# Scan layer of a four-layer kernel: who adds the scan directions, who makes the scan input, and in which order the features lie

## The chip, the cores and the metric

The kernel runs on one core of one Trainium2 chip. The metric is the time of one execution in microseconds (us), as the device reports it. The engines are TensorE (PE: matmuls, and PEld for its weight loads), VectorE (DVE), ScalarE (ACT), GpSimd (POOL) and SyncE (SP), which issues the DMAs here. They run beside each other and wait for each other by semaphores.

## The reference, cut to what matters

The input is (B, H, W, C) = (8, 16, 16, 64) in float32. Four layers follow each other, each as x = x + layer(group_norm(x)): a convolution, a memory whose weights are learnt over 16 steps, an attention, and the scan layer. The change is in the last one alone:

```python
feat = x @ in_w + in_b
inp, og, fg = jnp.split(feat, 3, axis=-1)
inp, og, lam = silu(inp), sigmoid(og), sigmoid(fg)
inp_o = einsum('...hd,...he->...hde', 1.0 - lam, inp)   # 128 channels
s_h = bidir_scan(inp_f, lam_f)          # h_t = lam_t * h_(t-1) + inp_t along axis 0
s_w = bidir_scan(inp_w, lam_w)          # the same along axis 1
out = einsum('...hde,...hd->...he', s_h + s_w, og)
out = layer_norm(out) * gamma + beta
return out @ out_w + out_b
```

Each bidir_scan is a forward and a backward scan, added. The layer calls the first three axes of x H, W and B, though they hold images, rows and columns. In the kernel's names, which this text uses, the scans therefore run along b (the 8 images) and along h (the 16 rows).

## The kernel before, in words

All data stay on the chip. In the scan layer the 128 partitions are the 128 channels, and the free axis has the 2048 positions (8 images of 16 x 16). `xn`, the normalised input, has 64 channels of images 0 to 3 on partitions 0 to 63 and those of images 4 to 7 on partitions 64 to 127.

**Features (PE, `feature`, L1286).** For each chunk n of two images (512 columns) one matmul makes feature 0 (forget) into PSUM bank n and one makes feature 1 (input) into bank 4 + n; feature 2 (output gate) follows later into banks 0 to 3. All are float32, which the profile counts as two matmul instructions (passes) each. They read `xn` straight on, in (b, h, w) order.

**ACT (L529).** For each chunk: `lam` = sigmoid of feature 0, written into sequences of 16 rows with one separator ahead (buffer order b, w, 1+h, through `seq_w`); `sig_i` = sigmoid of feature 1; `rest` = sigmoid(-feature 0) = 1 - lam; and lam once more in image sequences, `lam_b` (order w, h, 1+b, through `seq_b`). Then it copies the scan input into image sequences (`inp_b`) and makes the output gate `og`.

**DVE (L917 to L962)** makes `silu` of each chunk, scans each chunk along h forward into `sw` and backward into `rw` (544 elements each), then scans along b in four chunks by columns (`NWC`, 576 elements each) into `fb` and `rb`. It adds the last two of the four image chunks, multiplies the sums by the gate (`gate_chunk`), and at the end reduces the squares, scales, and adds the residual of the lower half.

**POOL (L370)** makes the scan input `rest * silu` of each chunk, adds `rw` to `sw` for each of the four chunks and `rb` to `fb` for the first two image chunks.

**PE (L1311)** clears banks 4 to 7, then adds through an identity matmul the summed h scans (16 matmuls of 128 columns) and the summed image scans (4 of 512) into these banks. When all four gate chunks are done, 16 output matmuls follow, 8 for the upper half of every image (q = 0) and 8 for the lower half (q = 1). ACT squares them and takes the roots.

`keep_warm` puts bf16 matmuls of zeros (512 columns) between the work of PE. Each engine does its instructions in the order written; semaphores alone join them.

Of the kernel before, what the change touches and what calls it, by code (L numbers as in the profile page):

```python
# [72 lines left out]
def conv_attn_scan_kernel(nc, xs_d, band_d, const_d, param_d, out_d):  # L73
    ctx = ExitStack()
    with ctx:
# [162 lines left out]
        rest = kbd  # L238
        forget_neg = sb("forget_neg", [P, 1])
# [17 lines left out]
        def seqs_b(buf, wc):  # L257

            n = W // NWC * H * (B + 1)
            return buf[:, wc * n:(wc + 1) * n]  # L260
# [26 lines left out]
        def _(pool):  # L287
# [81 lines left out]

            def scan_input(n):  # L370

                pool.wait_ge(sem("silu"), n + 1)
                pool.wait_ge(sem("lam_ready"), 2 * n + 2)
                pool.tensor_tensor(seq_w(inp, 2 * n, 2 * n + 2), bhw(rest)[:, 2 * n:2 * n + 2], bhw(silu)[:, 2 * n:2 * n + 2],
                                   ALU.mult).then_inc(sem("inp_ready"), 1)

            def both_along_h(n):
                cols = slice(2 * n * ROW, 2 * (n + 1) * ROW)
                pool.wait_ge(sem("scan_w"), n + 1)
                pool.tensor_tensor(sw[:, cols], sw[:, cols], rw[:, cols], ALU.add).then_inc(sem("pool_sum"), 1)  # L380

            for n in range(3):
                scan_input(n)
            both_along_h(0)
            scan_input(3)
            for n in range(1, 4):
                both_along_h(n)

            for wc in range(NWC - 2):
                pool.wait_ge(sem("scan_b"), wc + 1)  # L390
                pool.tensor_tensor(seqs_b(fb, wc), seqs_b(fb, wc), seqs_b(rb, wc), ALU.add).then_inc(sem("pool_sum"), 1)
# [6 lines left out]
        def _(act):  # L398
# [130 lines left out]
            for n in range(4):  # L529

                act.wait_ge(sem("feat_done"), 2 * n + 1)
                act.activation(seq_w(lam, 2 * n, 2 * n + 2), bhw(ps[:, n, :], 2), ACT.Sigmoid, bias=par("scan_b")[:, 0:1])\
# [6 lines left out]
                act.activation(rest[:, n * BANK:(n + 1) * BANK], ps[:, n, :], ACT.Sigmoid, scale=-1.0, bias=forget_neg[:, :])\  # L539
                   .then_inc(sem("lam_ready"), 1)  # L540
                act.activation(seq_b(lam_b, n), bhw(ps[:, n, :], 2), ACT.Sigmoid, bias=par("scan_b")[:, 0:1])\
                   .then_inc(sem("lam_b"), 1)
            for n in range(4):
                act.wait_ge(sem("inp_ready"), n + 1)
                act.activation(seq_b(inp_b, n), seq_w(inp, 2 * n, 2 * n + 2), ACT.Copy).then_inc(sem("inp_b"), 1)
# [21 lines left out]
        def _(dve):  # L567
# [340 lines left out]
            dve.tensor_scalar(forget_neg[:, :], par("scan_b")[:, 0:1], -1.0, None, ALU.mult)  # L908
# [13 lines left out]

            def scan_along_h(n):
                rows = slice(2 * n * ROW, 2 * (n + 1) * ROW)
                dve.wait_ge(sem("lam_ready"), 2 * n + 1)
                dve.wait_ge(sem("inp_ready"), n + 1)
                dve.tensor_tensor_scan(sw[:, rows], lam[:, rows], inp[:, rows], 0.0, ALU.mult, ALU.add)
                dve.tensor_tensor_scan(rw[:, rows][:, ::-1], lam[:, rows][:, ::-1], inp[:, rows][:, ::-1], 0.0, ALU.mult, ALU.add)\  # L928
                   .then_inc(sem("scan_w"), 1)

            for n in range(4):
# [4 lines left out]
            dve.wait_ge(sem("lam_b"), 4)  # L936
            dve.wait_ge(sem("inp_b"), 4)
            for wc in range(NWC):

                f, r, la, x = (seqs_b(buf, wc) for buf in (fb, rb, lam_b, inp_b))  # L940
                dve.tensor_tensor_scan(f, la, x, 0.0, ALU.mult, ALU.add)
                dve.tensor_tensor_scan(r[:, ::-1], la[:, ::-1], x[:, ::-1], 0.0, ALU.mult, ALU.add).then_inc(sem("scan_b"), 1)  # L942
            dve.wait_ge(sem("scan_b"), NWC)
# [5 lines left out]
            for q in range(2):  # L949
                for n in (2 * q, 2 * q + 1):  # L950
                    dve.wait_ge(sem("ysq"), n + 1)
                    dve.tensor_reduce(yv[:, 4 * n:4 * n + 4], ysq[:, n * 4 * C:(n + 1) * 4 * C].rearrange("p (i c) -> p i c", c=C),
                                      AX_X, ALU.add).then_inc(sem("yvar"), 1)
# [5 lines left out]
                dve.tensor_tensor(o, pr, rstd, ALU.mult).then_inc(sem("scaled_out"), 1)  # L959

# [5 lines left out]
        def _(pe):  # L966
# [319 lines left out]
            def feature(f, n, bank):  # L1286
                bh, half = n // 2, n % 2
                pe.matmul(ps[:, bank, :], par("scan_w")[64 * bh:64 * bh + 64, f * P:(f + 1) * P],
                          xn[64 * bh:64 * bh + 64, half * BANK:(half + 1) * BANK], start=True, stop=True).then_inc(sem("feat_done"), 1)
# [21 lines left out]
            n = W // NWC  # L1311
            for wc in range(NWC):
                pe.matmul(ps[:, 4 + wc, :], zero_bf[:, 0:P], zero_bf[:, :], start=True, stop=False)
            for bp in range(B // 2):
                pe.wait_ge(sem("pool_sum"), bp + 1)
                for wc in range(NWC):
                    pe.matmul(ps[:, 4 + wc, bp * BANK // 4:(bp + 1) * BANK // 4], ident,
                              sw[:, :].rearrange("p (b w s) -> p b w s", b=B, w=W)[:, 2 * bp:2 * bp + 2, wc * n:(wc + 1) * n, 1:],
                              start=False, stop=False)
            for wc in range(NWC):  # L1320
                if wc < NWC - 2:
                    pe.wait_ge(sem("pool_sum"), B // 2 + wc + 1)
                else:
                    pe.wait_ge(sem("sb_ready"), wc - (NWC - 2) + 1)
                pe.matmul(ps[:, 4 + wc, :], ident, seqs_b(fb, wc).rearrange("p (n s) -> p s n", s=B + 1)[:, 1:, :],
                          start=False, stop=True).then_inc(sem("sum_done"), 1)

            pe.wait_ge(sem("og_ready"), 4)
            pe.wait_ge(sem("tot_ready"), NWC)
            for q in range(2):  # L1330
# [5 lines left out]


# [107 lines left out]
```

## Time and profile before

| | us |
|---|---|
| median of 3 runs (lowest, highest) | 475.97 (475.49, 477.18) |
| span of the profiled execution, first to last instruction | 475.5 |
| PE busy over the span | 400.5 (84%) |
| DVE busy | 325.3 (68%) |
| POOL busy | 174.9 (37%) |
| ACT busy | 147.1 (31%) |
| mean granted TensorE clock | 0.816 |

The trace gives each instruction's start and duration in us from the span's start. A matmul's end is modelled, so the distance between the starts of two passes that follow each other says more than a duration. Instructions of DVE and ACT overlap slightly, and the distance of starts is again what one costs. The scan layer's features start at 421.5 us.

### The profile page before, as it was taken

To read this page: it belongs to the slowest core of one execution; us is meant where nothing else is said; L and a number is where in the kernel's file an instruction comes from. 1 tells how busy PE (TensorE), PEld (TensorE's weight loads), DVE (VectorE), ACT (ScalarE), POOL (GpSimd) and SP (SyncE) were. 2 spreads that over 40 slices of the span, in tenths; PEclk is the share of its full clock that TensorE was granted. 3 is DMA by queue.
4 is the path that set the end of the run, shared out by engine and by line. 5 is a ranking of instruction groups with operands and counts; after the bars stand their busy time and mean duration, and the time that the engine had idled before them with its cause. 6 is when DMAs were issued, how large, how long until landed. Compare 5 with 4: busy or idle time off the path is not lost.

```text
span 475.5 us, 6565 instructions
## 1 busy us (share of the span) xinstructions
PE 400.5 (84%) x2229; PEld 306.7 (65%) x2229; DVE 325.3 (68%) x562; ACT 147.1 (31%) x371; POOL 174.9 (37%) x216
## 2 busy tenths in 40 slices
PE   8888999889988988988988988988897748687564
PEld 3334898777877878877878868878733726342414
DVE  1455457677668567668567577577656998969983
ACT  2035433044134044134134134134041117158301
POOL 8000235256246146246236236236001604718611
PEclk9999858788779588779779679779799598897857
DMA  6000000000000000000000000000000000000001
GB/s 260 0 1 1 0 1 0 0 0 0 0 0 0 0 0 0 0 0 0 0 0 0 0 0 0 0 0 0 0 1 1 0 1 0 1 1 1 0 0 44
DMA packets 873, 3.73 MB, mean 8 GB/s; under 512 B 96, under 2 KB 96, under 8 KB 864
## 3 DMA queue, kind: packets, MB, share of 16 engines
q1 hardware_dynamic: 864, 3.62, 2.0%
q8 instruction: 5, 0.08, 0.1%
q14 instruction: 4, 0.03, 0.0%
HBM read 3.09 MB, written 0.52 MB: 8 GB/s over the span
## 4 chain that ended last, share of the span: by engine, by line
PE 59%; DVE 25%; issue 8%; ACT 7%; DVEq 0%; POOL 0%; ACTq 0%; POOLq 0%
PE ps L1090 14%; PE ps L1109 12%; PE ps L1099 7%; PE ps L1188 5%; DVE z_s L738 4%; PE ps L1114 3%; PE ps L991 2%; PE ps L1096 2%; PE ps L1176 2%; DVE arena_att L847 2%; PE ps L1026 2%; DVE rb L942 2%; DVE arena_att L854 1%; PE ps L1046 1%; DVE arena_att L928 1%
## 5 line engine op out<-in xcount | busy, mean ns | idle before, releaser
L307 POOL COPY k_now<-kbd 128x128 f32 x16 | 4.9, 304 | 180.4 <-PE ps L1188 135.4
L316 POOL TENSOR_TENSOR arena_mem<-arena_mem,keep_now 128x512 f32<-128x512 f32 x48 | 50.2, 1059 | 8.3 <-DVE arena_mem L759 8.2
L1090 PE MATMUL ps<-rbd,arena_mem 128*128 128x32 f32 x128 | 22.4, 327 | 28.0 <-DVE rbd L777 28.0
L1109 PE MATMUL ps<-arena_mem,u_tok 128*128 128x256 f32 x128 | 43.8, 451 | 0.0
L971 PE MATMUL ps<-zero 128*128 128x512 bf16 x140 | 37.9, 420 | 5.2 <-DVE uf L877 2.5
L1090 PEld LDWEIGHTS ps<-rbd,arena_mem 128*128 128x128 f32 x128 | 21.0, 248 | 31.1 <-issue 31.1
L450 ACT ACTIVATE act_u<-ps 128x128 f32<-128x128 f32 x32 | 8.9, 277 | 90.9 <-PE ps L1114 89.9
L759 DVE TENSOR_TENSOR arena_mem<-ps,arena_mem 128x512 f32<-128x512 f32 x48 | 33.0, 688 | 3.2 <-PE ps L1109 1.6
L718 DVE TENSOR_TENSOR ps<-ps,eta_e 128x512 f32<-128x512 f32 x48 | 33.1, 690 | 0.2 <-PE ps L1080 0.2
L1090 PE MATMUL ps<-act_u,arena_mem 128*128 128x32 f32 x256 | 32.8, 273 | 0.0
L1090 PEld LDWEIGHTS ps<-act_u,arena_mem 128*128 128x128 f32 x256 | 32.8, 200 | 0.0
L485 ACT ACTIVATE dz_tok<-ps 128x256 f32<-128x256 f32 x16 | 6.1, 383 | 84.3 <-PE ps L1099 84.3
L971 PEld LDWEIGHTS ps<-zero 128*128 128x128 bf16 x140 | 14.0, 107 | 26.8 <-issue 11.9
L1099 PE MATMUL ps<-const_sb,arena_mem 128*128 128x128 f32 x192 | 30.8, 285 | 0.0
L1090 PE MATMUL ps<-dz,arena_mem 128*128 128x32 f32 x128 | 30.2, 400 | 0.2
L1090 PEld LDWEIGHTS ps<-dz,arena_mem 128*128 128x128 f32 x128 | 28.5, 328 | 1.4 <-DVE dz L784 0.5
L465 ACT ACTIVATE arena_mem<-ps 128x512 f32<-128x512 f32 x48 | 28.8, 601 | 1.4 <-PE ps L1099 1.4
L1188 PEld LDWEIGHTS ps<-dz_tok,arena_mem 128*128 128x128 f32 x128 | 27.0, 290 | 2.8
L1109 PEld LDWEIGHTS ps<-arena_mem,u_tok 128*128 128x128 f32 x128 | 27.2, 238 | 2.0
L1109 PE MATMUL ps<-arena_mem,dz_tok 128*128 128x256 f32 x64 | 27.6, 526 | 0.0
L1188 PE MATMUL ps<-dz_tok,arena_mem 128*128 128x128 f32 x128 | 25.2, 363 | 0.0
L749 DVE SCALAR_TENSOR_TENSOR arena_mem<-ps,lrn,const_sb 128x512 f32<-128x512 f32 x32 | 24.0, 750 | 0.5
(284 smaller groups left out, 919.0 us busy)
## 6 DMA issues: line engine op xcount, KB each, us to landing
const_sb<-const SPq DMA_DIRECT2D x1, 931.5 KB, 5.3
param_sb<-param SPq DMA_DIRECT2D x1, 809.5 KB, 8.4
arena_conv<-band SPq DMA_DIRECT2D x1, 768.0 KB, 6.8
xs_sb<-xs SPq DMA_DIRECT2D x1, 512.0 KB, 3.4
out<-xh SPq DMA_DIRECT2D x2, 256.0 KB, 2.1
```

The lines of the kernel that those rows point to most:

```text
L316: pool.tensor_tensor(qe[:, m, :].rearrange("p (b d) -> p b d", b=8), we[:, m, :].rearrange("p (b d) -> p b d", b=8), keep_now[:, 0:8].unsq ...
L465: act.activation(wd[:, m, :], ps[:, bank, :], ACT.Copy).then_inc(sem(cp), 1)
L718: dve.tensor_tensor(v, v, eta_e[:, bass.ts(t, 8)].unsqueeze(2).broadcast_to([P, 8, C]), ALU.mult)\
L738: dve.scalar_tensor_tensor(z_s2[:, i, :], z_sq[:, i, :], 1.0 / (3.0 * GC), z_s1[:, i, :], ALU.add, ALU.mult)\
L749: dve.scalar_tensor_tensor(out[:, :].rearrange("p (j n) -> p j n", j=J), ps[:, 7, col:col + P].unsqueeze(1).broadcast_to([P, J, P]), scale ...
L759: dve.tensor_tensor(we[:, m, :], ps[:, m, :], qe[:, m, :], ALU.add).then_inc(sem(done), 1)
L971: pe.matmul(ps[:, bank, :], zero_bf[:, 0:P], zero_bf[:, :], start=True, stop=True)
L1090: mm = pe.matmul(ps[:, bank, col + 32 * j:col + 32 * j + 32], w[:, P * j:P * j + P], x[:, 32 * j:32 * j + 32], start=start, stop=True, ski ...
L1099: return pe.transpose(ps[:, bank, col:col + P], x, ident)
L1109: return pe.matmul(ps[:, m, cols], left, right[:, cols], start=False, stop=False, skip_group_check=True)
L1114: mm = pe.matmul(ps[:, 4, 32 * j:32 * j + 32], w10[:, P * j:P * j + P], kbd[:, bass.ds(t * P + 32 * j, 32)], start=True, stop=True)
L1188: mm = pe.matmul(ps[:, 3, P * j:P * j + P], k_fbd[:, P * j:P * j + P], dz_tok[:, 0, :], start=False, stop=False, skip_group_check=True)
```

## The change

The diff, without the lines that only follow from it:

```diff
-        rest = kbd
-        forget_neg = sb("forget_neg", [P, 1])
-        NWC = 4
-        def seq_w(buf, lo, hi):
-            return buf[:, :].rearrange("p (b w s) -> p b s w", w=W, s=H + 1)[:, lo:hi, 1:H + 1, :]
+        NHC = 4
+        HC = H // NHC
+        def seq_h(buf, n):
+            return buf[:, :].rearrange("p (n s) -> p n s", s=H + 1)[:, 2 * n * W:2 * (n + 1) * W, 1:H + 1]
         def seq_b(buf, n):
-            return buf[:, :].rearrange("p (w h s) -> p s h w", w=W, h=H)[:, 1 + 2 * n:3 + 2 * n]
+            return buf[:, :].rearrange("p (h w s) -> p s w h", w=W, h=H)[:, 1 + 2 * n:3 + 2 * n]
...
@@ gpsimd
-            def scan_input(n):
-                pool.wait_ge(sem("silu"), n + 1)
-                pool.wait_ge(sem("lam_ready"), 2 * n + 2)
-                pool.tensor_tensor(seq_w(inp, 2 * n, 2 * n + 2), bhw(rest)[...], bhw(silu)[...], ALU.mult)
-            def both_along_h(n): ...   # sw = sw + rw
-            for wc in range(NWC - 2): ...   # fb = fb + rb
...
@@ scalar
+            def forget_rows(n):
...
-                act.activation(seq_w(lam, 2 * n, 2 * n + 2), bhw(ps[:, n, :], 2), ACT.Sigmoid, ...)
+                act.activation(seq_h(lam, n), ps[:, n, :].rearrange("p (n h) -> p n h", h=H), ACT.Sigmoid, ...)
...
-                act.activation(rest[:, n * BANK:(n + 1) * BANK], ps[:, n, :], ACT.Sigmoid, scale=-1.0, bias=forget_neg[:, :])
...
+            def input_by_image(n):
+                act.wait_ge(sem("inp_ready"), n + 1)
+                act.activation(seq_b(inp_b, n), seq_h(inp, n).rearrange("p (b w) h -> p b w h", b=2), ACT.Copy)
             for n in range(4):
-                act.wait_ge(sem("inp_ready"), n + 1)
-                act.activation(seq_b(inp_b, n), seq_w(inp, 2 * n, 2 * n + 2), ACT.Copy)
+                forget_rows(n)
+                if n:
+                    input_by_image(n - 1)
+            input_by_image(3)
...
             for n in range(4):
-                if n == 3:
+                if n == 2:
                     root(0)
...
@@ vector
-            dve.tensor_scalar(forget_neg[:, :], par("scan_b")[:, 0:1], -1.0, None, ALU.mult)
...
+            def scan_input(n):
+                dve.wait_ge(sem("lam_ready"), n + 1)
+                dve.wait_ge(sem("silu"), n + 1)
+                dve.scalar_tensor_tensor(seq_h(inp, n), seq_h(lam, n), 1.0, cols_h(silu, n), ALU.subtract, ALU.mult, reverse0=True)
...
-            for n in range(4):
-                silu_chunk(n)
-                if n:
-                    scan_along_h(n - 1)
-            scan_along_h(3)
+            silu_chunk(0)
+            scan_input(0)
+            for n in range(4):
+                if n < 3:
+                    silu_chunk(n + 1)
+                    scan_input(n + 1)
+                scan_along_h(n)
             dve.wait_ge(sem("lam_b"), 4)
             dve.wait_ge(sem("inp_b"), 4)
...
-            for wc in range(NWC - 2, NWC):
-                dve.tensor_tensor(seqs_b(fb, wc), seqs_b(fb, wc), seqs_b(rb, wc), ALU.add).then_inc(sem("sb_ready"), 1)
-            for wc in range(NWC):
-                gate_chunk(wc)
...
+            scan_along_b(0)
+            scan_along_b(1)
+            gate_chunk(0)
+            scan_along_b(2)
+            gate_chunk(1)
+            scan_along_b(3)
+            gate_chunk(2)
+            square_sums_of(0)
+            square_sums_of(1)
+            gate_chunk(3)
+            scaled_rows(0)
+            square_sums_of(2)
+            square_sums_of(3)
+            scaled_rows(1)
...
@@ tensor
             def feature(f, n, bank):
+                x = xn[64 * bh:64 * bh + 64, half * BANK:(half + 1) * BANK]
+                if f < 2:
+                    x = x.rearrange("p (b h w) -> p b w h", b=2, h=H)
...
-            for bp in range(B // 2):
-                pe.wait_ge(sem("pool_sum"), bp + 1)
-                for wc in range(NWC):
-                    pe.matmul(ps[:, 4 + wc, bp * BANK // 4:(bp + 1) * BANK // 4], ident,
-                              sw[:, :].rearrange("p (b w s) -> p b w s", b=B, w=W)[:, 2 * bp:2 * bp + 2, wc * n:(wc + 1) * n, 1:], ...)
+            def add_along_h(buf, bp):
+                for hc in range(NHC):
+                    pe.matmul(ps[:, 4 + hc, bp * BANK // 4:(bp + 1) * BANK // 4], ident,
+                              buf[:, :].rearrange("p (b w s) -> p b s w", b=B, w=W)[:, 2 * bp:2 * bp + 2, 1 + hc * HC:1 + (hc + 1) * HC, :], ...)
+            def add_along_b(buf, hc, last):
+                return pe.matmul(ps[:, 4 + hc, :], ident, seqs_b(buf, hc).rearrange("p (n s) -> p s n", s=B + 1)[:, 1:, :], ...)
+            def out_rows(q):
+                pe.wait_ge(sem("tot_ready"), 2 * q + 2)
+                for b in range(B): ...   # the output matmuls of one half, as before
+            for bp in range(B // 2):
+                pe.wait_ge(sem("scan_h"), 2 * bp + 1)
+                add_along_h(sw, bp)
+                pe.wait_ge(sem("scan_h"), 2 * bp + 2)
+                add_along_h(rw, bp)
+            pe.wait_ge(sem("og_ready"), 4)
+            for hc in range(NHC):
+                pe.wait_ge(sem("scan_b"), 2 * hc + 1)
+                add_along_b(fb, hc, False)
+                pe.wait_ge(sem("scan_b"), 2 * hc + 2)
+                add_along_b(rb, hc, True).then_inc(sem("sum_done"), 1)
+                if hc == 2:
+                    out_rows(0)
+            out_rows(1)
```

In words: forward and backward scans are no longer added by POOL and DVE; PE adds both, each through its own identity matmul. The scan input is one DVE operation on lam and silu, (1 - lam) * silu, so the second sigmoid and POOL's product go. Features 0 and 1 are made in (b, w, h) order, so that lam and the input lie along h as the scans along h read them; the moving operand of these matmuls now steps through `xn`. The image scans are chunked by rows (four rows of every image) instead of columns, so the first two chunks hold the upper half of every image, and its output matmuls come ahead of the last chunk's sum. The output-gate features and the residual are as before.

## Rows read from the trace of the kernel before

**Rows 1.** Chain that ended last, behind 400 us: shares by line; start us, length us, what.

```profile
by line: DVE rb L942 11.1%; issue 10.4%; DVE arena_att L928 7.6%; DVE arena_conv L941 6.6%; PE ps L1333 6.6%; DVE uf L877 6.3%; DVE hf L883 5.8%; DVE arena_mem L927 5.6%; PE ps L1325 5.3%; ACT arena_mem L532 2.2%; DVE silu_ex L920 1.9%; DVE
...
463.65 0.14 issue
```

**Rows 2.** Timeline of DVE, 418 to 476: start us, us, engine line op out<-in xcount.

```profile
427.99 1.28 DVE L927 TENSOR_TENSOR_SCAN arena_mem<-arena_mem 128x544 f32<-128x544 f32 x1
429.19 2.30 DVE L928 TENSOR_TENSOR_SCAN arena_att<-arena_mem 128x544 f32<-128x544 f32 x1
...
435.48 0.72 DVE L920 SCALAR_TENSOR_TENSOR silu_ex<-ps,param_sb,vbd 128x512 f32<-128x512 f32 x1
...
439.99 2.36 DVE L927 TENSOR_TENSOR_SCAN arena_mem<-arena_mem 128x544 f32<-128x544 f32 x1
...
455.44 1.32 DVE L941 TENSOR_TENSOR_SCAN arena_conv<-arena_att 128x576 f32<-128x576 f32 x1
456.69 1.32 DVE L942 TENSOR_TENSOR_SCAN rb<-arena_att 128x576 f32<-128x576 f32 x1
458.05 1.43 DVE L945 TENSOR_TENSOR arena_conv<-arena_conv,rb 128x576 f32<-128x576 f32 x2
```

**Rows 3.** Timeline of POOL, 418 to 476.

```profile
425.20 1.28 POOL L374 TENSOR_TENSOR arena_mem<-kbd,silu_ex 128x512 f32<-128x512 f32 x1 [8.85 <-DVE silu_ex L920]
...
438.88 4.59 POOL L380 TENSOR_TENSOR arena_mem<-arena_mem,arena_att 128x544 f32<-128x544 f32 x2
```

**Rows 4.** Windows: stretch, length, busy us (instructions) of PE, PEld, DVE, ACT, POOL; PEclk; DMA.

```profile
427.00:430.00 3.00, 1.16 (x4) 0.29 (x2) 2.67 (x3) 3.00 (x5) 1.84 (x1) 1.00 0.01 3
430.00:431.00 1.00, 0.08 (x1) 0.00 (x0) 1.00 (x1) 1.00 (x3) 0.35 (x1) 0.79 0.00 0
448.00:463.00 15.00, 8.94 (x11) 2.45 (x10) 13.38 (x13) 0.00 (x0) 4.72 (x2) 0.50 0.00 0
```

**Rows 5.** Timeline of ACT, 418 to 476.

```profile
422.76 1.12 ACT L532 ACTIVATE arena_mem<-ps,param_sb 128x512 f32<-128x512 f32 x1 [1.84 <-PE ps L1288]
423.68 0.65 ACT L537 ACTIVATE vbd<-ps,param_sb 128x512 f32<-128x512 f32 x1
424.22 0.69 ACT L539 ACTIVATE kbd<-ps,forget_neg 128x512 f32<-128x512 f32 x1
```

**Rows 6.** Timeline of PE, 418 to 476, then single passes from four narrow windows.

```profile
418.55 1.07 PE L1277 MATMUL ps<-const_sb,xc 128*128 128x128 f32 x8
...
420.36 1.25 PE L971 MATMUL ps<-zero 128*128 128x512 bf16 x5
421.54 5.58 PE L1288 MATMUL ps<-xn,param_sb 64*128 64x512 f32 x18
...
433.91 3.60 PE L971 MATMUL ps<-zero 128*128 128x512 bf16 x8
...
422.07 0.59 PE L1288 MATMUL ps<-xn,param_sb 64*128 64x512 f32 x1
...
422.50 0.59 PE L1288 MATMUL ps<-xn,param_sb 64*128 64x512 f32 x1
...
459.94 1.09 PE L1325 MATMUL ps<-arena_conv,const_sb 128*128 128x512 f32 x1
...
460.85 1.09 PE L1325 MATMUL ps<-arena_conv,const_sb 128*128 128x512 f32 x1
```

**Rows 7.** Groups of DVE's instructions by line: xcount | busy us, mean ns | idle before.

```profile
L809 DVE TENSOR_REDUCE wms<-arena_mem 128x128 f32<-128x1024 f32 x1 | 1.9, 1902 | 0.0
...
L816 DVE TENSOR_REDUCE wms<-arena_mem 128x64 f32<-128x512 f32 x1 | 1.1, 1054 | 0.0
```

**Rows 8.** Timeline of all engines, 468 to 474.

```profile
469.70 0.38 ACT L561 ACTIVATE qt<-ps 128x256 f32<-128x256 f32 x1 [0.32 <-PE ps L1333]
470.26 0.73 DVE L952 TENSOR_REDUCE yv<-qt 128x4 f32<-128x256 f32 x2
...
472.32 0.69 DVE L962 TENSOR_TENSOR xh<-xh,arena_mem 128x512 f32<-128x512 f32 x1
```

More of the change, by code:

```diff
@@ L368, in _ @@
             separators(inp_b, B)
-            def scan_input(n):
-                pool.wait_ge(sem("silu"), n + 1)
-                pool.wait_ge(sem("lam_ready"), 2 * n + 2)
[L374 to L391, printed above, removed]
             pool.wait_ge(sem("scaled_out"), 1)
@@ L528, in _ @@
             act.wait_ge(sem("pool_set"), POOL_SET["scan"])
-            for n in range(4):
+            def forget_rows(n):
                 act.wait_ge(sem("feat_done"), 2 * n + 1)
-                act.activation(seq_w(lam, 2 * n, 2 * n + 2), bhw(ps[:, n, :], 2), ACT.Sigmoid, bias=par("scan_b")[:, 0:1])\
+                act.activation(seq_h(lam, n), ps[:, n, :].rearrange("p (n h) -> p n h", h=H), ACT.Sigmoid, bias=par("scan_b")[:, 0:1])\
                    .then_inc(sem("lam_ready"), 1)
@@ L538, in _ @@
                    .then_inc(sem("sig_ready"), 1)
[L539 to L542, printed above, removed]
+                act.activation(seq_b(lam_b, n), ps[:, n, :].rearrange("p (b w h) -> p b w h", b=2, w=W), ACT.Sigmoid,
+                               bias=par("scan_b")[:, 0:1]).then_inc(sem("lam_b"), 1)
+            def input_by_image(n):
+                act.wait_ge(sem("inp_ready"), n + 1)
+                act.activation(seq_b(inp_b, n), seq_h(inp, n).rearrange("p (b w) h -> p b w h", b=2), ACT.Copy).then_inc(sem("inp_b"), 1)
             for n in range(4):
-                act.wait_ge(sem("inp_ready"), n + 1)
-                act.activation(seq_b(inp_b, n), seq_w(inp, 2 * n, 2 * n + 2), ACT.Copy).then_inc(sem("inp_b"), 1)
+                forget_rows(n)
+                if n:
+                    input_by_image(n - 1)
+            input_by_image(3)
             for n in range(4):
@@ L921, in silu_chunk @@
                    .then_inc(sem("silu"), 1)
+            def scan_input(n):
+                dve.wait_ge(sem("lam_ready"), n + 1)
+                dve.wait_ge(sem("silu"), n + 1)
+                dve.scalar_tensor_tensor(seq_h(inp, n), seq_h(lam, n), 1.0, cols_h(silu, n), ALU.subtract, ALU.mult, reverse0=True)\
+                   .then_inc(sem("inp_ready"), 1)
             def scan_along_h(n):
                 rows = slice(2 * n * ROW, 2 * (n + 1) * ROW)
-                dve.wait_ge(sem("lam_ready"), 2 * n + 1)
@@ L926, in scan_along_h @@
                 dve.wait_ge(sem("inp_ready"), n + 1)
-                dve.tensor_tensor_scan(sw[:, rows], lam[:, rows], inp[:, rows], 0.0, ALU.mult, ALU.add)
+                dve.tensor_tensor_scan(sw[:, rows], lam[:, rows], inp[:, rows], 0.0, ALU.mult, ALU.add).then_inc(sem("scan_h"), 1)
                 dve.tensor_tensor_scan(rw[:, rows][:, ::-1], lam[:, rows][:, ::-1], inp[:, rows][:, ::-1], 0.0, ALU.mult, ALU.add)\
-                   .then_inc(sem("scan_w"), 1)
-            for n in range(4):
-                silu_chunk(n)
-                if n:
-                    scan_along_h(n - 1)
@@ L946, in _, with scan_along_b @@
-            for wc in range(NWC):
-                gate_chunk(wc)
[L949 to L953, printed above, removed]
+                   .then_inc(sem("scan_h"), 1)
+            def scan_along_b(hc):
+                f, r, la, x = (seqs_b(buf, hc) for buf in (fb, rb, lam_b, inp_b))
+                dve.tensor_tensor_scan(f, la, x, 0.0, ALU.mult, ALU.add).then_inc(sem("scan_b"), 1)
+                dve.tensor_tensor_scan(r[:, ::-1], la[:, ::-1], x[:, ::-1], 0.0, ALU.mult, ALU.add).then_inc(sem("scan_b"), 1)
@@ L1287, in feature @@
                 bh, half = n // 2, n % 2
-                pe.matmul(ps[:, bank, :], par("scan_w")[64 * bh:64 * bh + 64, f * P:(f + 1) * P],
-                          xn[64 * bh:64 * bh + 64, half * BANK:(half + 1) * BANK], start=True, stop=True).then_inc(sem("feat_done"), 1)
+                x = xn[64 * bh:64 * bh + 64, half * BANK:(half + 1) * BANK]
+                if f < 2:
+                    x = x.rearrange("p (b h w) -> p b w h", b=2, h=H)
+                pe.matmul(ps[:, bank, :], par("scan_w")[64 * bh:64 * bh + 64, f * P:(f + 1) * P], x, start=True, stop=True)\
+                  .then_inc(sem("feat_done"), 1)
             for n in range(4):
@@ L1308, in _ @@
             keep_warm(4, 4)
[L1311 to L1330 removed]
+            for hc in range(NHC):
+                pe.matmul(ps[:, 4 + hc, :], zero_bf[:, 0:P], zero_bf[:, :], start=True, stop=False)
+            def add_along_h(buf, bp):
+                for hc in range(NHC):
+                    pe.matmul(ps[:, 4 + hc, bp * BANK // 4:(bp + 1) * BANK // 4], ident,
+                              buf[:, :].rearrange("p (b w s) -> p b s w", b=B, w=W)[:, 2 * bp:2 * bp + 2, 1 + hc * HC:1 + (hc + 1) * HC, :],
+                              start=False, stop=False)
+            def add_along_b(buf, hc, last):
+                return pe.matmul(ps[:, 4 + hc, :], ident, seqs_b(buf, hc).rearrange("p (n s) -> p s n", s=B + 1)[:, 1:, :],
+                                 start=False, stop=last)
+            def out_rows(q):
+                pe.wait_ge(sem("tot_ready"), 2 * q + 2)
                 for b in range(B):
@@ L1335, in _ @@
                         mm.then_inc(sem("out_mm"), 1)
+            for bp in range(B // 2):
[4 more added lines that the diff above has]
+            pe.wait_ge(sem("og_ready"), 4)
+            for hc in range(NHC):
+                pe.wait_ge(sem("scan_b"), 2 * hc + 1)
[5 more added lines that the diff above has]
+            out_rows(1)
 def _constants():
```

30 lines of the change are left out of this document (16 added, 14 removed).

## The prediction, made before the result was known

> **What bounds the kernel now.** I read the chain of waits of the last stage first, then the timelines of VectorE (DVE), GpSimd (POOL), ScalarE (ACT) and TensorE (PE) over it, then single matmul passes and the granted clock. The change touches only what starts at 421 us; the 421 us before it stay.
>
> Behind 400 us the chain's largest items in this stage are DVE's scans (L942, L928, L941, L927: 30.9% together), then PE's output matmuls (L1333) and identity sums of the image scans (L1325) [rows 1]: it runs over DVE to the last scan, then over PE, the last gate, PE again and a short tail. DVE goes from scan to scan between 428.0 and 458.0. But they don't cost what they could: a forward scan of 544 takes 1.28 us (427.99), the same scan 2.30 in reverse; and it isn't the direction, since a reverse scan takes 1.32 with POOL at rest (456.69) and a forward one 2.36 beside a POOL addition (439.99) [rows 2, 3]. POOL's operations take 2.3 us each beside scans and 1.28 alone (425.20). So nine POOL operations (three of the four scan inputs, four h sums, two image sums) each hold DVE up by about 1.03 us: 9.3 us of those 30.
>
> PE had time: between 448 and 463 us it is busy 8.9 of 15 us, at a granted clock of 0.50 (1.2 GHz); until 430 it had 1.00 (2.4 GHz) [rows 4].
>
> **The change part by part: DVE, ACT, POOL.** POOL's ten operations and DVE's two additions of 576 (1.43 us together) go, and with them the 9.3 us. DVE gets four scan inputs of 512 elements. The trace has no such operation (SBUF only, rows of 16 in 17); the nearest are the silu chunk, 0.72, and half the pair at L945, 0.72 for 576; gapped rows of 16 are no step from element to element, so 0.65 from start to start, the 0.72 less the overlap of 0.08 that the scans show; above, POOL's own 1.28 for the product alone. Four at 0.65 are 2.6 us. A wait of DVE on its own result costs some 0.03 (the scan's end at 458.01 to 458.05). A scan costs 1.20 (544; 427.99 to 429.19) or 1.25 (576; 455.44 to 456.69) from start to start.
>
> ACT loses the 1-lam sigmoid (four of some 0.55 from start to start) and writes lam in rows instead of at a step of 17: 0.55 instead of 0.92, the difference between L537 and L532 [rows 5]. Its copies of the input (like lam at a step, some 0.95) move in between. Behind a copy waits the next lam; the copy of n-1 needs a scan input that is over 2 us old by then, so nothing waits, but for the last copy, behind which only the output gates stand, which are wanted 15 us later. The bias of 1-lam (one tiny DVE operation) goes too: under 0.1.
>
> If PE followed at once, DVE would do silu and input 0 from 424.3, 1 by 427.7, and then 2.4 for each pair of scans and 1.4 for each silu with its input: image scans from 440.1, and these take 2.5 us a chunk instead of 1.25 + 2.35.
>
> **PE is where I expect the gain to go.** All adding moves to it: 32 matmuls of 128 columns instead of 16, 8 of 512 instead of 4; an fp32 matmul is two passes. And the way they read changes: the h sums now step 17 elements (68 B) from column to column, where they read runs of 16; the image sums step 9 (36 B) as before; the features of lam and input step 16 (64 B), where they read straight on.
>
> What does such a pass cost? At the full clock a contiguous pass of 512 takes 0.43 us (422.07 to 422.50), one of 128 (1.07 - 0.27)/7 = 0.113, if the last outlasts its turn like one of 512, by 0.16 [rows 6]. The only strided passes are those of L1325, 0.91 us (459.94 to 460.85), all at half clock, where twice 0.43 would be 0.86. So the step takes longer than the halved array needs, and if it is the reading that limits, the full clock doesn't help. DVE says the same of SBUF: a reduction with a step of 64 elements, in the memory layer, goes from 1.054 us for 512 to 1.902 for 1024, 1.66 ns an element [rows 7], where L945 reads 576 straight on in 0.72, 1.25 ns with its fixed part; 512 x 1.66 is 0.85. And ACT takes 1.7 times as long to write at a step [rows 5]. Bounds for a strided pass of 512 at full clock: 0.43 from below (contiguous; nothing suggests less), 0.91 from above. I take 0.88, midway between DVE's 0.85 and the 0.91 of PE's own row: that row is the nearest, but at half clock some of its 0.91 may be the array's; a pass of 128 is a quarter and 0.005 more, 0.225.
>
> The Trainium skill (SBUF — State Buffer, Door 1: The DMA port swizzle) says that SBUF has 16-byte lines and that an access which goes to a new line each time pays for it. All three steps do so. By it the sum is the one below; it gives no price, and no run here shows it for PE at full clock.
>
> Now the path, with 0.88 (0.85 and 0.91 in brackets):
> - Features start at 421.54 as before. The second input feature is the fourth on its half of the rows: 421.54 + 0.1 (the first pass gives way after 0.53) + 8 x 0.88 + 0.16 (what a pass of 0.59 outlasts its 0.43) = 428.85. Its sigmoid (0.69) ends at 429.6 and silu 1 starts; silu and input 1, scans 0, silu and input 2, scans 1: 1.4 + 2.4 + 1.4 + 2.4; silu 3 runs 437.2 to 437.9 (437.7; 438.1). Before: 436.2.
> - PE waits for silu 3, then eight bf16 fillers of (1.25 - 0.38)/4 = 0.217 and 0.1: 439.75. Clock: before, the grant fell within 430 to 431, when PE had worked 1.16 of the last 3 us; now PE is hardly idle there, so I count 2.4 GHz [rows 4, 6].
> - 64 passes of 128 at 0.225: 14.4, to 454.15. The last scan along h ends by 443.5: PE waits for none.
> - Image sums 0 to 2: 12 passes of 0.88, 10.55, to 464.7. DVE stands at gate 0 until sum 0 is done (457.9); the scans of row chunks 2 and 3 are queued behind it and gate 1, but end at 461.1 and 464.6, ahead of PE's need (463 and 466.5).
> - Output rows of the upper half, which move ahead of image sum 3: 16 passes of 0.113, 1.8, to 466.5; their squares, sums and scaling lie beside PE's next work. Image sum 3: 3.5, to 470.0.
> - 0.2 to the gate (the 0.16 and a wait), 0.7 for it: 470.95. Lower half: 0.14 + 15 x 0.113 + 0.27 = 2.1, to 473.05 [rows 1, 6].
> - Tail: square 0.38, sum 0.41, two waits, and 2.02 from the last sum (470.99) to the end of the last addition (473.01): 2.86, to 475.9 (474.9; 477.1) [rows 8].
>
> Before, that end was 473.01. So +2.9 us (+1.9; +4.1). The out DMA behind it stays. The span was 475.5, the median of the runs 475.97: the 0.5 outside stays too. **Forecast: 475.97 + 2.9 = 478.9 us**, 477.9 to 480.1 by the price of a pass. What hid the DVE gain is PE as bound: from 439.75 it has 32 us of work in a row, where DVE's two pairs of h scans (4.8), eight image scans (10.0) and gates (2.6) are 17.4.
>
> **Rivals.** (1) Not slower: strided passes go with the clock, so 0.455 at 2.4 GHz, half of the row's 0.91. Then features cost what they did, silu 3 ends at 434.6, the sums along h are done at 444.0 (436.4 + 64 x 0.119), and DVE leads again: image scans 0 and 1 to 445.1, gate 0 at 446.1 behind its sum, then 2.5 and 0.6 a chunk; gate 3 done at 454.6, output 2.1, tail 2.85: end 459.55, 13.5 us sooner, 462.5. For it: passes that read straight on do so: the bf16 ones of 512, all the same work, take 0.217 from start to start at 1.00, and 8 take 3.60 at half clock (433.91) [rows 6]. Against: the 0.91 is over the 0.86 that the clock alone gives, and the DVE rows. It decides below a price: between 0.85 and 0.91 the end moves 2.2 us, 39 us per us of a pass, so it breaks even with before at 0.85 - 1.9/39 = 0.80 us: under that the change is not slower.
> The Trainium skill (TensorE: Matmul & The Clock Gate, Part 1: The HAM clock gate) has back-to-back matmuls start N/2.4 ns apart when warm, N/1.2 when cold, with no word of a step. [...]
> (2) The features aren't slowed (64 rows in two halves that overlap, 18 passes in 5.58 us [rows 6]), only the sums: silu 3 ends at 434.6, 3.3 us sooner: 475.6, no change. Against: each half reads its own 64 partitions at the same step.
> (3) The change doesn't free the scans: if the reverse ones stay at 2.3 without POOL, scans 0 and 1 put silu 3 back by 2.06: 481.0. Against: the 1.32 at 456.69.
>
> **How the numbers follow.** Forecast 0.62, (1) 0.19, something between (1) and before, a pass at 0.6 to 0.8, 0.06, (2) 0.09, (3) 0.04. A measurement of this kernel tells about 0.3% (1.4 us) from no change. Faster: (1), the between and a third of (2): 0.28. Slower: 0.53 of the forecast, which at its lower price is just past the line, and (3): 0.57. Within: 0.15. The forecast's own range is 476.5 to 481.5; with (1), whose chance is as large as what may be left out, it is 462 to 481.5.
>
> **What would show it.** The image sum's pass at a granted clock of 1.00: 0.85 to 0.91 from start to start, or near 0.45. The h sum's pass: 0.22 or 0.12. PE without idle time from 440 to 470, DVE waiting at gate 0 for PE for some 9 us; or DVE full and PE waiting for scans. Every scan at 1.28 to 1.33. The first silu at 426 or 424. The forecast is wrong if the chain of waits still runs over DVE from 440 to 455, or if the grant falls to 0.50 while PE adds.

## The result, and the profile after

| | before | after |
|---|---|---|
| median (lowest to highest), us | 475.96 (468.61 to 477.55), 20 runs | 481.18 (475.2 to 484.12), 20 runs |
| span of the profiled execution | 475.5 | 478.7 |
| PE busy, mean granted clock | 400.5, 0.816 | 414.8, 0.841 |
| DVE, POOL, ACT busy | 325.3, 174.9, 147.1 | 316.5, 152.9, 143.7 |

The changed kernel is slower: 1.0117 times the time before, 95% interval 1.0078 to 1.0155, or +5.6 us where +2.9 was forecast (the medians lie 5.2 apart). (Ratios here leave out executions more than 1.5% above the fastest one of the same kernel.)

DVE after, its timeline from the first silu to the end (start us, us, line, operation; idle time before it in brackets):

```profile
426.29 0.75 DVE L903 SCALAR_TENSOR_TENSOR silu_ex<-ps,param_sb,vbd 128x512 f32<-128x512 f32 x1 [3.16 <-ACT vbd L517]
427.15 0.69 DVE L910 SCALAR_TENSOR_TENSOR arena_mem<-arena_mem,silu_ex 128x512 f32<-128x512 f32 x1
...
432.33 1.27 DVE L917 TENSOR_TENSOR_SCAN arena_att<-arena_mem 128x544 f32<-128x544 f32 x1
...
437.34 0.73 DVE L903 SCALAR_TENSOR_TENSOR silu_ex<-ps,param_sb,vbd 128x512 f32<-128x512 f32 x1
...
447.29 1.33 DVE L924 TENSOR_TENSOR_SCAN rb<-arena_att 128x576 f32<-128x576 f32 x1
457.84 0.69 DVE L825 TENSOR_TENSOR arena_conv<-ps,uf 128x512 f32<-128x512 f32 x1 [9.23 <-PE ps L1326]
...
475.55 0.69 DVE L964 TENSOR_TENSOR xh<-xh,arena_mem 128x512 f32<-128x512 f32 x1
```

The reverse scan that took 2.30 beside POOL [rows 2] takes 1.27, and DVE is through two image chunks at 448.6. Then it stands for 9.23 us at gate 0, which waits for PE's image sums (L1326). The last addition, which ended at 473.01 [rows 8], ends at 476.24.

PE after, its timeline:

```profile
421.79 10.62 PE L1293 MATMUL ps<-xn,param_sb 64*128 64x512 f32 x20
433.64 1.12 PE L1293 MATMUL ps<-xn,param_sb 64*128 64x512 f32 x2 [1.23 <-ACT arena_att L519]
434.70 1.90 PE L973 MATMUL ps<-zero 128*128 128x512 bf16 x8
...
439.87 1.92 PE L1321 MATMUL ps<-arena_mem,const_sb 128*128 128x128 f32 x8
441.61 1.94 PE L1321 MATMUL ps<-arena_att,const_sb 128*128 128x128 f32 x8
...
453.92 2.00 PE L1326 MATMUL ps<-arena_conv,const_sb 128*128 128x512 f32 x2
455.73 2.00 PE L1326 MATMUL ps<-rb,const_sb 128*128 128x512 f32 x2
...
464.84 1.97 PE L1333 MATMUL ps<-cm,arena_conv 128*128 128x128 f32 x16
...
471.30 2.05 PE L1333 MATMUL ps<-cm,arena_conv 128*128 128x128 f32 x16 [0.86 <-DVE arena_conv L825]
```

Eight passes of the h sums start every 1.75 us (0.22 each), two of the image sums every 1.82 (0.91 each). PE has no idle time between 439.87 and the end of image sum 3. The chain that ended last now runs over PE there, where it ran over DVE's scans (start us, us, what):

```profile
440.03 14.06 PE ps L1321 x64
454.09 10.92 PE ps L1326 x12
```

The windows of the same kernel (length, busy us of PE, PEld, DVE, ACT, POOL; granted clock):

```profile
427.00:430.00 3.00, 3.00 (x10) 1.39 (x7) 1.07 (x3) 1.97 (x4) 0.00 (x0) 0.62 0.00 0
...
440.00:450.00 10.00, 10.00 (x48) 9.37 (x47) 8.62 (x8) 3.46 (x5) 0.00 (x0) 1.00 0.00 0
450.00:460.00 10.00, 10.00 (x26) 5.13 (x25) 2.16 (x3) 0.00 (x0) 0.00 (x0) 1.00 0.00 0
460.00:470.00 10.00, 10.00 (x26) 3.45 (x24) 5.78 (x7) 1.07 (x3) 0.00 (x0) 1.00 0.01 2
```

The image sums run at a granted clock of 1.00, where before had 0.50 [rows 4], and a pass of 512 costs the same 0.91 us [rows 6].

Below, the stage is the time from the start of the first feature to the end of DVE's program, 0.03 us before the end of the span: 53.92 us in the profiled execution of before, 56.90 in that of after. The difference, 2.98, is the forecast's; the timed runs say nearly twice as much. So there were two questions: is it the reading at a step, and where is the other half?

### The profile page after: what moved, and what is told of

Its sections match the earlier page's. It is cut to its first block, busy times and chain, and to the rows that moved or that the text cites. A ratio compares the mean times of both kernels' runs of the same rounds, so it can differ in the third digit from the quotient of the medians.

```text
span 478.7 us, 6628 instructions
## 1 busy us (share of the span) xinstructions
PE 414.8 (87%) x2269; PEld 314.9 (66%) x2269; DVE 316.5 (66%) x563; ACT 143.7 (30%) x367; POOL 152.9 (32%) x206
## 4 chain that ended last, share of the span: by engine, by line
PE 66%; DVE 21%; issue 7%; ACT 5%; DVEq 0%; POOL 0%; ACTq 0%; POOLq 0%
PE ps L1092 15%; PE ps L1111 12%; PE ps L1101 7%; PE ps L1190 4%; DVE z_s L724 4%; PE ps L1326 3%; PE ps L1321 3%; PE ps L1116 3%; PE ps L993 2%; PE ps L1098 2%; PE ps L1178 2%; DVE arena_att L831 2%; PE ps L1028 2%; PE ps L1293 1%; PE ps L973 1%
## 5 line engine op out<-in xcount | busy, mean ns | idle before, releaser
L1092 PE MATMUL ps<-rbd,arena_mem 128*128 128x32 f32 x128 | 23.8, 341 | 28.0 <-DVE rbd L763 28.0
L1092 PEld LDWEIGHTS ps<-rbd,arena_mem 128*128 128x128 f32 x128 | 22.4, 263 | 31.1 <-issue 31.1
L973 PE MATMUL ps<-zero 128*128 128x512 bf16 x140 | 35.7, 402 | 7.3 <-DVE uf L861 2.5
L973 PEld LDWEIGHTS ps<-zero 128*128 128x128 bf16 x140 | 13.5, 103 | 26.5 <-issue 6.8
L1190 PEld LDWEIGHTS ps<-dz_tok,arena_mem 128*128 128x128 f32 x128 | 26.0, 281 | 2.8
```

Of the source, the lines that this page charges most:

```text
L973: pe.matmul(ps[:, bank, :], zero_bf[:, 0:P], zero_bf[:, :], start=True, stop=True)
L1092: mm = pe.matmul(ps[:, bank, col + 32 * j:col + 32 * j + 32], w[:, P * j:P * j + P], x[:, 32 * j:32 * j + 32], start=start, stop=True, ski ...
L1190: mm = pe.matmul(ps[:, 3, P * j:P * j + P], k_fbd[:, P * j:P * j + P], dz_tok[:, 0, :], start=False, stop=False, skip_group_check=True)
```

## The experiments

**1. Reading at a step, taken away.** `step_in_psum` is the changed kernel with all three kinds of matmuls reading SBUF straight on; the other order is made by the address that they write in PSUM. The number of matmuls stays.

```diff
...
-                    x = x.rearrange("p (b h w) -> p b w h", b=2, h=H)
+                    out = ps[:, bank, :].rearrange("p (b w h) -> p b h w", b=2, w=W)
...
-                    pe.matmul(ps[:, 4 + hc, bp * BANK // 4:(bp + 1) * BANK // 4], ident,
-                              buf[...].rearrange("p (b w s) -> p b s w", ...)[:, 2 * bp:2 * bp + 2, 1 + hc * HC:1 + (hc + 1) * HC, :],
+                    pe.matmul(ps[:, 4 + hc, ...].rearrange("p (b h w) -> p b w h", b=2, h=HC), ident,
+                              buf[...].rearrange("p (b w s) -> p b s w", ...)[:, 2 * bp:2 * bp + 2, :, 1 + hc * HC:1 + (hc + 1) * HC],
...
-                return pe.matmul(ps[:, 4 + hc, :], ident, seqs_b(buf, hc).rearrange("p (n s) -> p s n", s=B + 1)[:, 1:, :],
+                return pe.matmul(ps[:, 4 + hc, :].rearrange("p (s n) -> p n s", s=B), ident,
+                                 seqs_b(buf, hc).rearrange("p (n s) -> p n s", s=B + 1)[:, :, 1:],
```

(In the h and image sums the pattern of the buffer keeps its own order, sequence by sequence.) `sums_straight` does this for the h sums and image sums alone, `features_straight` for the features alone.

> The changed kernel, but every matmul of the features, the h sums and the image sums reads SBUF straight on and writes PSUM at the step instead. Same count, same columns, same results. Theory R (a step in what PE reads from SBUF costs a pass 0.91 us per 512 columns whatever the clock): passes fall to 0.43 (512) and 0.113 (128), PE stops being the bound, stage about 40 to 41 us, time about 13 us under the kernel before. Rival N (PE is the bound by the number of added matmuls, whichever way they read): stage 56 to 57, time as the changed kernel. Rival P (the step costs as much when it lies in PSUM): stage 56 to 57 too, with passes of 0.91.

> The changed kernel with the step moved to PSUM for the h sums and image sums alone; the features read at a step. Theory R: 32 h-sum matmuls take 7.2 us instead of 14.1, image sums 0.86 each instead of 1.82, DVE's scans become the bound: stage about 43 us, time about 10.5 us under the kernel before. Rival N: no change against the changed kernel (56.9).

> The changed kernel with the step moved to PSUM for the features alone; the sums read at a step as in the changed kernel. Theory R: the first silu about 2 us sooner, silu 3 and with it PE's additions 3.3 us sooner, stage 53.6, time within 1 us of the kernel before. Rival N: no change against the changed kernel (stage 56.9).

`before_again`, the kernel before unchanged, ran beside them:

> The kernel before, unchanged, for a second trace. In the first traces the scan stage (first feature to the end of the span) took 53.9 us before and 56.9 after, +3.0, but the medians of the runs differ by 5.2 us. Theory C (the clock's grant lies otherwise in other executions): the stage of before is shorter than 53.9 here, by 1 to 3 us, with the output matmuls at a granted clock of 1.00 instead of 0.50. Theory D (the traces are typical, the rest is spread ahead of the stage): 53.9 within 0.3 us.

| kernel | median us (runs) | ratio to before | stage in its trace |
|---|---|---|---|
| before, beside them | 474.12 (19) | | |
| before_again | 476.13 (10) | 1.0044 (0.9998 to 1.0090) | 53.91 |
| step_in_psum | 466.91 (4, from 459.24 to 469.31) | medians: 0.985 | 43.75 |
| sums_straight | 466.92 (4) | 0.9831 (0.9763 to 0.9900) | 45.20 |
| features_straight | 478.75 (10) | 1.0085 (1.0049 to 1.0121) | 57.84 |

PE of `step_in_psum`, timeline:

```profile
429.85 2.07 PE L1294 MATMUL ps<-xn,param_sb 64*128 64x512 f32 x2 [1.81 <-ACT arena_att L519]
431.85 3.60 PE L973 MATMUL ps<-zero 128*128 128x512 bf16 x8
...
438.73 1.15 PE L1322 MATMUL ps<-arena_mem,const_sb 128*128 128x128 f32 x8
439.72 1.15 PE L1322 MATMUL ps<-arena_att,const_sb 128*128 128x128 f32 x8
...
446.64 1.02 PE L1327 MATMUL ps<-arena_conv,const_sb 128*128 128x512 f32 x2
447.50 1.02 PE L1327 MATMUL ps<-rb,const_sb 128*128 128x512 f32 x2
```

A pass of 128 now takes 0.99/8 = 0.124 us instead of 0.22, one of 512 takes 0.43 instead of 0.91. The same number of matmuls is cheap, so the price of the change is the reading and not the adding. The stage falls by 13.15 us, less than expected: the sums along h start at 438.73, although silu 3 ends at 434.28. PE is busy from 429.85 on, at a granted clock of 0.53 until 437, and the eight zero matmuls alone take 3.60 us (1.90 in after). `sums_straight` misses its 43 us in the same way: its eight take 2.88, and its sums along h start at 438.82.

`features_straight` missed by more. Its silu 3 ends 3.0 us sooner after the first feature, as expected (3.3), but PE, windows and timeline:

```profile
424.00:427.40 3.40, 1.37 (x3) 0.29 (x2) 3.29 (x4) 3.40 (x6) 0.00 (x0) 1.00 0.00 0
427.40:434.00 6.60, 6.42 (x11) 2.04 (x12) 6.38 (x9) 5.10 (x8) 0.00 (x0) 0.50 0.00 0
```

```profile
429.58 3.60 PE L973 MATMUL ps<-zero 128*128 128x512 bf16 x8
...
467.88 3.35 PE L1334 MATMUL ps<-cm,arena_conv 128*128 128x128 f32 x16 [0.85 <-DVE arena_conv L825]
```

PE, sooner done with the features, idles, works at a granted 0.50 afterwards, and the fillers eat the gain: the sums along h start 17.71 us after the first feature, in after 18.08. And the last output matmuls take 3.35 us instead of 2.05, at a granted 0.56 (468 to 471.3). So the price of the fillers depends on the grant, and both matter to the end.

**2. The fillers, moved.** `fillers_early` is `step_in_psum` with other places for the zero matmuls: eight ahead of the third output-gate feature and six ahead of the fourth, where PE waits for lam, instead of eight ahead of the fourth and four behind silu 3.

```diff
-                if n == 3:
+                if n == 2:
                     pe.wait_ge(sem("silu"), 2)
                     keep_warm(4, 8)
+                if n == 3:
+                    keep_warm(4, 6)
...
             pe.wait_ge(sem("silu"), 4)
-            keep_warm(4, 4)
```

> The changed kernel with all steps moved to PSUM, and the zero matmuls moved: 8 ahead of the third output-gate feature, where PE idled 1.8 us in the run step_in_psum, 6 ahead of the fourth, none behind silu 3. Theory R with fillers on the path: in step_in_psum the grant fell to 0.50 at 430 and the fillers at that clock put the h sums back to 438.7, while the last silu ended 434.3. Here the grant stays at 1.00 and the sums start 1 us behind that silu; DVE leads, stage about 40 us instead of 43.8, time 12 to 14 us under the kernel before. Rival (the grant falls all the same): stage 43 to 45.

462.58 us (4 runs; before beside it 474.82, 7 runs), ratio 0.9759 (0.9711 to 0.9808), stage 40.23. It beats both kernels. Its PE and its DVE, timelines:

```profile
427.10 1.67 PE L973 MATMUL ps<-zero 128*128 128x512 bf16 x7 [0.16 <-issue]
...
434.11 1.15 PE L1323 MATMUL ps<-arena_mem,const_sb 128*128 128x128 f32 x8
```

```profile
432.45 0.73 DVE L903 SCALAR_TENSOR_TENSOR silu_ex<-ps,param_sb,vbd 128x512 f32<-128x512 f32 x1
...
444.01 0.69 DVE L825 TENSOR_TENSOR arena_conv<-ps,uf 128x512 f32<-128x512 f32 x1 [0.28 <-PE ps L1328]
```

The sums along h start 0.93 us after silu 3, and gate 0 waits 0.28 us where it waited 9.23: DVE leads again, and the time that the scans gained reaches the end. The grant is 1.00 from 430 to 450, as expected.

**3. What a step costs.** `step_prices` is the changed kernel with 56 fp32 matmuls of 128 columns behind its last work, eight for each step of the moving operand; their results are not used.

```diff
+            flat = param[:, 0:1536]
+            for _ in range(8):
+                pe.matmul(ps[:, 7, 0:P], ident, flat.rearrange("p (n s) -> p s n", s=1)[:, 0, 0:P], start=True, stop=True)
+            ...   # the same for s = 2, 3, 4, 6, 8 and 12
```

> The changed kernel, with 56 fp32 matmuls of 128 columns appended at the end, 8 for each step of their moving operand in SBUF: 1, 2, 3, 4, 6, 8 and 12 elements (4 to 48 bytes); their results are not used. Per pass, from start to start at a granted clock of 1.00: theory L (lines of 16 bytes, each fetched once): 0.11 at step 1, growing until step 4 (16 bytes), then 0.22 at 4, 6, 8 and 12. Theory S (any step that is not straight on costs the same): 0.22 from step 2. Theory D (price grows with the distance): steps 6, 8, 12 dearer one after the other.

PE, timeline; one row for each step, in that order:

```profile
474.04 1.95 PE L1353 MATMUL ps<-param_sb,const_sb 128*128 128x128 f32 x16
475.82 1.98 PE L1355 MATMUL ps<-param_sb,const_sb 128*128 128x128 f32 x16
477.64 2.93 PE L1357 MATMUL ps<-param_sb,const_sb 128*128 128x128 f32 x16
480.40 3.83 PE L1359 MATMUL ps<-param_sb,const_sb 128*128 128x128 f32 x16
484.05 3.84 PE L1361 MATMUL ps<-param_sb,const_sb 128*128 128x128 f32 x16
487.71 3.91 PE L1363 MATMUL ps<-param_sb,const_sb 128*128 128x128 f32 x16
491.45 3.80 PE L1365 MATMUL ps<-param_sb,const_sb 128*128 128x128 f32 x16
```

The distance of the starts over 16 gives 0.111 us a pass at step 1, 0.114 at 2, 0.173 at 3, 0.228 at 4, 0.229 at 6, 0.234 at 8; all at a granted 1.00. Two elements from each 16 bytes cost nothing, one costs 2.05 times as much, and a longer step hardly more. That is theory L in its two plateaus, though its growth starts only behind step 2, and against S and D. The Trainium skill (Advanced Engine Details and Errata, Memory Cachelines) says that at least two hits on a 16-byte line are needed to absorb the access latency; steps 1 and 2 agree with it.

**4. The other half: looks at more executions.** `after_again` (timed) and `after_look3` to `after_look5` are the changed kernel, `before_look2` and `before_look3` the kernel before, all unchanged.

> The changed kernel, unchanged, on the same chip as fresh runs of the kernel before. The traces give +3.2 us of span and +0.5 us outside it, the medians +5.2. Theory D (the first trace of before is one of its slow executions, 475.5 of 469.2 to 475.8): the stage of the changed kernel is 56.9 within 0.3 again, the ratio of runs 1.010 or more. Theory L (chance in the first runs): ratio 1.006 to 1.008.

> The kernel before, one look. Its runs fall in groups by the mean granted clock: 0.816 with spans of 474 to 476, 0.822 with 473, 0.833 with 472, 0.829 with 469.4. Theory C: in the groups below 474 the scan stage is shorter than 53.9 us, with PE at a granted clock of 1.00 in it. Theory E: the stage is 53.9 and the time is saved ahead of it.

> As before_look2: another execution, for another of the groups. Theory C: stage under 53 us where the span is under 474; theory E: 53.9 in each.

> The changed kernel once more, one look. Theory C: its scan stage is the same in every execution, since PE is never idle in it and the grant stays at 1.00: 56.8 to 57.0 us from the first feature to the end, whatever the span, and spans differ only by where the first feature starts. Rival: the stage varies as in before (51.85 to 53.92 in the traces of before).

> As the look before it: stage 56.8 to 57.0 by theory C; by the rival other values where the mean granted clock of the execution is above 0.85 or under 0.835.

> As the two looks before it: stage 56.8 to 57.0 by theory C; the first feature between 418 and 425 us, and the span that start plus 56.9.

| stage, us | by execution | mean |
|---|---|---|
| before | 53.92, 53.91, 53.44, 51.85; 51.86 in before_longer (below) | 53.0 |
| after | 56.90, 56.89, 57.99, 60.84, 57.99 | 58.1 |

`after_again` took 481.2 us (4 runs), ratio 1.0138 (1.0104 to 1.0171), its stage 56.89, as its theory D had it. The stage of before varies (51.85 in `before_look3`, its theory C), and the theory C set for the looks at after was wrong: that stage is not constant either. Nor does the mean granted clock of an execution tell which it is (57.99 at 0.841 and at 0.856, 60.84 at 0.839), and `after_look5` starts its first feature at 414.65, outside the 418 to 425 expected. In all five executions silu 3 starts 15.55 us after the first feature. What varies is PE beside it and at the end; `after_look4`, PE's timeline and windows:

```profile
434.00 3.19 PE L973 MATMUL ps<-zero 128*128 128x512 bf16 x7 [0.33 <-issue]
437.13 1.56 PE L1293 MATMUL ps<-xn,param_sb 64*128 64x512 f32 x2
...
440.36 1.92 PE L1321 MATMUL ps<-arena_mem,const_sb 128*128 128x128 f32 x8
...
471.79 3.46 PE L1333 MATMUL ps<-cm,arena_conv 128*128 128x128 f32 x16 [0.85 <-DVE arena_conv L825]
```

```profile
424.00:428.00 4.00, 4.00 (x12) 1.73 (x9) 1.84 (x3) 2.97 (x5) 0.00 (x0) 0.57 0.00 0
428.00:431.00 3.00, 2.36 (x6) 0.47 (x3) 2.89 (x4) 3.00 (x5) 0.00 (x0) 1.00 0.00 0
431.00:434.00 3.00, 2.07 (x2) 0.63 (x4) 2.89 (x4) 3.00 (x5) 0.00 (x0) 0.54 0.00 0
434.00:440.00 6.00, 6.00 (x16) 2.09 (x16) 5.89 (x7) 4.50 (x7) 0.00 (x0) 0.66 0.00 0
```

The grant is low over the fillers (0.66 from 434 to 440), so the sums along h start 20.62 us after the first feature (18.08, 18.08, 19.17 and 19.17 in the others), and the last output matmuls take 1.4 us longer (0.55 from 471.8 to 475.3). In before the grant falls in the image sums [rows 4] and costs at the output matmuls: 5.87 us in the profiled execution (first row), 3.81 in `before_look3` (second), where the grant is back at 1.00 by then. Timeline of PE, and the windows of the two:

```profile
463.79 5.87 PE L1333 MATMUL ps<-cm,arena_conv 128*128 128x128 f32 x32 [0.94 <-DVE arena_conv L840]
462.02 3.81 PE L1333 MATMUL ps<-cm,arena_conv 128*128 128x128 f32 x32 [0.94 <-DVE arena_conv L840]
```

```profile
463.80:469.60 5.80, 5.80 (x32) 5.67 (x32) 1.03 (x3) 1.34 (x4) 0.00 (x0) 0.63 0.00 0
462.00:465.90 3.90, 3.81 (x32) 3.63 (x32) 1.13 (x4) 1.38 (x5) 0.00 (x0) 1.00 0.00 0
```

**5. Before with the grant held up.** `before_warm` puts zero matmuls into PE's idle time ahead of its waits for the sums.

```diff
             for bp in range(B // 2):
+                for _ in range(5 if bp > 1 else 0):
+                    pe.matmul(ps[:, 4, :], zero_bf[:, 0:P], zero_bf[:, :], start=False, stop=False)
...
             for wc in range(NWC):
+                for _ in range(8 if wc < 3 else 0):
+                    pe.matmul(ps[:, 4 + wc, :], zero_bf[:, 0:P], zero_bf[:, :], start=False, stop=False)
```

> The kernel before, with zero matmuls put into PE's idle time ahead of the waits for the last two sums along h (5 each) and for image sums 0 to 2 (8 each); they add zeros to the banks being summed. Theory G, that before's span varies with the granted clock of its last matmuls (the output matmuls L1333 took 5.87 and 5.39 us in executions with the grant at 0.50 there, 3.81 in one with 1.00): the grant stays near 1.00 from 440 to 466 us, the image sums' passes still take 0.91 us from start to start, L1333 takes 3.8 us in the trace, the stage from the first feature to the end takes 51.5 to 52.3, and the median of the runs falls by 1 to 2.5 us, to about 473, with less spread than the kernel before beside it. Rival: the spread comes from the stages ahead of 421 us; then the median stays within 0.7 us and the spread too.

Its trace is as theory G has it, windows and timeline:

```profile
452.00:456.00 4.00, 4.00 (x13) 1.28 (x12) 4.00 (x3) 0.00 (x0) 0.89 (x1) 1.00 0.00 0
456.00:460.00 4.00, 3.29 (x7) 0.84 (x6) 3.61 (x6) 0.00 (x0) 0.00 (x0) 1.00 0.00 0
```

```profile
457.45 3.89 PE L1329 MATMUL ps<-arena_conv,const_sb 128*128 128x512 f32 x4 [0.71 <-DVE arena_conv L945]
462.28 3.81 PE L1337 MATMUL ps<-cm,arena_conv 128*128 128x128 f32 x32 [0.95 <-DVE arena_conv L840]
```

Stage 51.77, grant 1.00, output matmuls 3.81; four passes of image sums still take 3.89 (3.98 in before, at 0.50), so the clock hardly helps them in before either. The timed runs don't bear out the rest: a median of 474.73 (12 runs, 472.11 to 477.11) beside 475.44 (17 runs, 468.3 to 477.13); the ratio, taken as above, is 1.0037 (0.9996 to 1.0078). The spread stays. It comes in good part from ahead of the stage, the rival's place: the first feature starts between 419.39 and 421.54 in the traces of before, between 414.65 and 421.79 in those of after, whose program up to there is the same but for one tiny operation.

**6. The time outside the span.** The reported time less the span is 1.81 us on average over 54 runs of before and 2.26 over 24 of after. `before_longer` appends 64 one-column zero matmuls to PE's program.

```diff
+            for _ in range(64):
+                pe.matmul(ps[:, 4, 0:1], zero_bf[:, 0:P], zero_bf[:, 0:1], start=True, stop=True)
```

> The kernel before, with 64 zero matmuls of one column appended behind its last output matmul, where nothing waits for them (2269 and more matmuls in the program, as in the changed kernel). The time outside the span (reported time less span) is 1.8 us in every run of before and 2.3 in every run of the changed kernel. If the longer program is the cause (its instruction queue moves 6 packets in the changed kernel, 5 in before), this kernel shows 2.3; if it is anything else in the change, 1.8.

473.17 us with a span of 471.3, so 1.87, although its instruction queue moved 6 packets, as in after (5 in before): the longer program is not the cause of the 0.45. What is stays open.

## Why the prediction was right in kind and half the size

By its own steps, against the trace of after, whose first feature starts 0.25 us later (421.79):

| step | forecast | after |
|---|---|---|
| scans without POOL, start to start | 1.20 (544), 1.25 (576) | 1.18 to 1.20, 1.25 to 1.27 |
| features, a pass | 0.88 | 0.86 (422.72 to 423.57) |
| scan input on DVE | 0.65 | 0.61 apart (430.52 to 431.13) |
| silu 3 | 437.2 to 437.9 | 437.34 to 438.07 |
| start of the h sums | 439.75 | 439.87 |
| h sums, all 64 passes | 14.4 | 14.05 (439.87 to 453.92) |
| image sums, a pass | 0.88 | 0.91 |
| wait of DVE at gate 0 | some 9 | 9.23 |
| end of the last addition | 475.9 | 476.24 |

The mechanism was right: PE is the bound, and its strided reads are what bounds it. That the end fits within 0.1 us, the later start taken off, is in part luck: the image sums cost 0.91, the price for which the forecast had 477.1, and the features and h sums, cheaper than forecast, make up for it. (The forecast's 39 us per us of a pass is 37 by its own 2.2 us between 0.85 and 0.91; its break-even of 0.80 stays.) Rival (1), that these passes go with the clock, falls with 0.91 at a granted 1.00 and with experiment 3. Its end, 13.5 us sooner, is a stage of some 40.5; with reads straight on the stage does come near it (45.20, 43.75, and 40.23 with the fillers moved). Rival (2) falls: the first silu starts 4.50 us after the first feature, 2.80 in `fillers_early`. So does (3): no scan is at 2.3.

Two sentences failed, on the clock and on the time outside the sum, not on the price of the reads.

"**Now PE is hardly idle there, so I count 2.4 GHz**": in the profiled execution the grant fell too (0.62 from 427 to 430, PE busy all the time), but was back before the fillers. In three of the four other executions it was low over them, and in one at the last output matmuls as well: mean stage 58.1 instead of 56.9, **+1.2 us**. I had weighed idle time alone, and the wait of 1.23 us for lam ahead of the third output-gate feature (433.64) was not in my list. Why the grant fell where PE was busy stays open.

"**The 0.5 outside stays too**": I took the profiled execution of before, span 475.5, for its median, 475.97. But 1.8 us lie outside the span, so that execution took about 477.3, at the upper end of its runs; its output matmuls had run in part at half clock (0.63 on average, experiment 4), which they don't in every execution. Mean stage 53.0 instead of 53.92: **+0.9**. And outside the span the changed kernel takes **0.45** more.

With the 2.98 of the pair of traces that is 2.98 + 1.2 + 0.9 + 0.45 = 5.5 us, against 5.6 measured. The fit is closer than the terms allow. Means of five stages that spread over 2 and 4 us are no better than about 1 us, and the sum takes the first feature to start equally late in both, while in these traces its mean start is 420.5 in before and 419.5 in after (420.7 without the one at 414.65). So the terms are shown in kind, by the looks, and their sizes are rough. That the first two come from the granted clock is read from the rows; `before_warm` confirms it in its trace but not in its times.

## What to carry to other kernels

Before work is moved to an idle engine, price its access patterns there: here an identity matmul that read one fp32 element from each 16 bytes or more cost twice a straight one, and the same reordering written into PSUM cost almost nothing. Before a sum is made against one trace, set the trace's own time, not its span, beside the median, and ask which of its terms ran at the lower clock and whether they do so in every execution. Fillers behind a wait on the path are themselves on the path, and at half clock they cost most (3.60 us instead of 1.90 for eight).

## What the runs showed of the hardware that was not expected

- A step on the side of PSUM is almost free: 0.43 us for 512 columns (as straight on), 0.124 for 128 (0.111 straight on).
- A step of two fp32 elements in SBUF is free for PE (0.114 against 0.111), one of four doubles the price (0.228), and longer ones add next to nothing (0.234 at eight).
- The grant fell to 0.57 over a stretch in which PE was busy for 4.00 of 4.00 us with strided features on 64 rows (`after_look4`, 424 to 428), and stayed at 1.00 over 30 us of strided sums on 128 rows.
